# Key blocks of the linear attention's sums projected one tile sooner, context chunks split in the first tile of a chunk

**Profiler page.** The page is one execution under the profiler, slowest core; times in us unless marked ns, Lnnn a source line. Parts: engine busy times, 40 slices in busy tenths (PEclk is TensorE's granted clock), DMA queues, the critical chain, the costliest instruction groups (busy, mean ns, idle before and its releaser), DMA issues.

```text
span 1276.0 us, 28260 instructions
## 1 busy us (share of the span) xinstructions
PE 1190.6 (93%) x10014; PEld 1056.9 (83%) x10014; DVE 879.2 (69%) x1950; ACT 738.2 (58%) x1330; POOL 536.0 (42%) x561
## 2 busy tenths in 40 slices
PE   5999999999877999999999999999999996998888
PEld 4888888888757878888788888887888896887888
DVE  5666666666647888787878878788777644666664
ACT  4656556566555666666576665766666643544432
POOL 2423232233235354463653635535445764633400
PEclk9999999999988999999999999999999998998999
DMA  4211111110031111011001110111001024023000
GB/s 142 75 43 44 53 32 42 54 40 1 2 80 67 49 47 52 1 48 48 19 30 48 48 48 0 48 48 37 11 0 50 18 105 133 2 67 108 1 9 8
DMA packets 42689, 56.12 MB, mean 44 GB/s; under 512 B 3410, under 2 KB 41602, under 8 KB 42626
## 3 DMA queue, kind: packets, MB, share of 16 engines
q1 hardware_dynamic: 41810, 54.23, 13.5%
q10 hardware_dynamic: 816, 1.05, 0.3%
HBM read 54.81 MB, written 0.46 MB: 43 GB/s over the span
## 4 chain that ended last, share of the span: by engine, by line
PE 57%; DVE 7%; DMA 2%; issue 2%; ACT 2%; SPq 1%; POOL 1%; DVEq 0%; ACTq 0%
PE att_bank L104 16%; PE att_bank L106 14%; PE att_bank L105 14%; PE att_bank L1857 6%; PE att_bank L1815 3%; DMA att_raw_n<-in_ctx 1%; DVE att_cn L2112 1%; DVE att_pr L2166 1%; DMA tail_x<-in_x 1%; SPq L1293 1%; DVE tail_full L1431 1%; PE att_bank L1569 1%; DVE tail_hid L1450 0%; PE att_bank L942 0%; PE att_bank L1387 0%
## 5 line engine op out<-in xcount | busy, mean ns | idle before, releaser
L2338 POOL TENSOR_TENSOR att_sq<-att_work,att_sq 128x500 fp32r<-128x500 f32 x90 | 119.8, 1331 | 159.8 <-DVE att_sq L2132 159.8
L2342 POOL TENSOR_TENSOR attention_kk<-att_work,attention_kk 128x500 fp32r<-128x500 f32 x90 | 122.0, 1355 | 153.0 <-DVE attention_kk L2140 153.0
L104 PE MATMUL att_bank<-att_pT,att_cn 125*128 125x448 f32 x384 | 157.1, 409 | 7.2 <-DVE att_pT L2181 6.6
L1995 ACT ACTIVATE att_pr<-att_pr,att_nmx 112x1500 f32<-112x1500 f32 (+1 forms) x96 | 108.5, 1130 | 71.0 <-DVE att_nmx L2169 71.0
L106 PE MATMUL att_bank<-att_pT,att_cn 125*128 125x448 f32 x384 | 140.9, 367 | 0.0
L105 PE MATMUL att_bank<-att_pT,att_cn 125*128 125x448 f32 x384 | 140.4, 366 | 0.0
L2181 DVE TENSOR_TENSOR att_pT<-att_bank,att_pT 125x448 fp32r<-125x448 f32 x192 | 118.1, 616 | 14.5 <-ACT att_pT L2011 14.3
L537 DVE SCALAR_TENSOR_TENSOR attention_kk<-kvs_keys_ps,kvs_bk,attention_kk 64x500 fp32r<-64x500 f32 x96 | 70.9, 738 | 81.5 <-ACT attention_kk L421 79.9
L2166 DVE TENSOR_SCALAR_CACHE_REDUCE att_pr<-att_bank 112x500 f32<-112x500 f32 x192 | 121.7, 675 | 6.3 <-PE att_bank L106 4.9
L1857 PEld LDWEIGHTS att_bank<-all_ident,att_pr 112*125 112x125 f32 x768 | 109.6, 189 | 14.3 <-ACT att_pr L1995 2.3
L292 PE MATMUL kvs_feat<-kvs_f,attention_kk 128*125 128x256 f32 x768 | 112.6, 285 | 6.3 <-DVE attention_kk L537 6.2
(11 more groups left out here) (279 smaller groups left out, 3421.4 us busy)
## 6 DMA issues: line engine op xcount, KB each, us to landing
attention_raw_t<-in_ctxT SPq DMA_DIRECT2D x45, 500.0 KB, 3.9
att_raw_n<-in_ctx SPq DMA_DIRECT2D x16, 750.0 KB
kvs_raw_q<-in_wq SPq DMA_DIRECT2D x8, 256.0 KB, 3.9
tail_wo_raw<-in_wo SPq DMA_DIRECT2D x4, 512.0 KB, 4.4
tail_down_w<-in_down SPq DMA_DIRECT2D x8, 256.0 KB, 4.0
tail_gate_w<-in_gate SPq DMA_DIRECT2D x7, 256.0 KB, 2.9
tail_up_w<-in_up SPq DMA_DIRECT2D x7, 256.0 KB, 3.2
tail_gate_w<-in_gate SPq DMA_DIRECT2D x1, 1760.0 KB, 7.1
```

The source lines that it names most:

```text
L104: nc.tensor.matmul(out, w_lo, x_hi, start=start, stop=False, skip_group_check=True)
L1995: nc.scalar.activation(pr[:, j, keys], pr[:, j, keys], ACT.Exp, scale=-1.0, bias=nmx[:, j:j + 1], accum_out=z[:, 4 * u + j, c:c + 1]).then ...
L2338: nc.gpsimd.tensor_tensor(sq[1][:, i % 2, :], work[:, i % 2, :], sq[0][:, i % 2, :].bitcast(F32), ALU.subtract).then_inc(sq_lo, 1)
L2342: nc.gpsimd.tensor_tensor(kk[:, c, 2 + gi, :], work[:, i % 2, :], kk[:, c, gi, :].bitcast(F32), ALU.subtract).then_inc(k_lo, 1)
```

**Timings so far.**

| what | us |
|---|---|
| median of 3 runs | 1274.75 |
| the profiled execution's own time | 1277.79 |
| its span | 1276.0 |
| TensorE busy, whole span | 1190.6 (93%) |
| TensorE busy in 80 to 288 us (four contexts and more) | 203.18 of 208 |
| VectorE / ScalarE / GpSimd busy in 80 to 288 us | 132.18 / 124.18 / 67.47 |
| TensorE's wait for the query bank, last context (L104 of `project`'s bank <- L565) | 1.5, once |
| ScalarE, mean of one: emptying a feature bank L474 | 0.687 |
| ScalarE, mean of one: root L444 and L446 | 0.628 and 0.668 |
| ScalarE, mean of one: split of the query weights L434 | 0.616 |
| ScalarE, split of a chunk L413; GpSimd, low part L680 | 1.035; 2.344 |

**Reference program.**

```python
# layer 1 cross-attention (linear): sums over the context
k = heads(key, Wk, bk, Sk)                      # key = value = ctx, (8, 1500, 256); 16 heads of 16
v = heads(value, Wv, bv, Sk)
k_prime = relu(einsum('bhnd,fd->bhnf', k, Wkf)) * attention_mask[:, None, :, None]
kv = einsum('bhnf,bhne->bhfe', k_prime, v)
k_sum = sum(k_prime, axis=2)
# layer 0 cross-attention: the queries
q = (hidden_states @ Wq).reshape(B, S, 16, 128)
q = q_norm_w * (q * rsqrt(mean(q * q, axis=-1) + eps))
```

**Change tried.**

`keys_at` says which key block is projected, and emptied, in which tile, on TensorE, ScalarE and VectorE alike. Before, a chunk's two blocks were projected in tiles 0 and 2 of the chunk ahead; after, in tile 3 of the chunk two ahead and tile 1 of the chunk ahead, so one tile sooner: in a context, tiles 1, 3, 5, 7, 9 and 11 in place of 0, 2, 4, 6, 8 and 10. The chunk split goes from the second tile of a chunk to the first (in the first context's first chunk it stays). VectorE still takes the first half of a block in its own tile and the second half in the next, and in the last context it now does so too. The first context has an extra block in tile 0; the last context has three blocks left, in tiles 0, 2 and 4, in place of four in tiles 0, 2, 3 and 5.

```diff
@@ -194,10 +194,10 @@
 
             return slice(n, n + 1) if isinstance(n, int) else bass.ds(n, 1)
 
-        def split_at(i, last, t):
+        def split_at(i, first, last, t):
 
             c, n = divmod(t, TPC)
-            if n != 1 or (last and c > 0):
+            if n != (1 if first and c == 0 else 0) or (last and c > 0):
                 return []
             return [(i, c + 2)] if c + 2 < KC else [(i + 1, c + 2 - KC)]
 
@@ -205,14 +205,15 @@
 
             return [(n, 2 * i + n) for n in range(2) if t - after == ((0, 3) if last else (4, 8))[n]]
 
-        def keys_at(i, last, t):
+        def keys_at(i, first, last, t):
 
             c, n = divmod(t, TPC)
             if last:
-                return {0: [(i, 1, 0)], 2: [(i, 1, 1)], 3: [(i, 2, 0)], 5: [(i, 2, 1)]}.get(t, [])
-            if n not in (0, 2):
-                return []
-            return [(i, c + 1, n // 2)] if c + 1 < KC else [(i + 1, 0, n // 2)]
+                return {0: [(i, 1, 1)], 2: [(i, 2, 0)], 4: [(i, 2, 1)]}.get(t, [])
+            if n % 2 == 0:
+                return [(i, 1, 0)] if first and t == 0 else []
+            m = c + (1 if n == 1 else 2)
+            return [(i, m, (3 - n) // 2)] if m < KC else [(i + 1, m - KC, (3 - n) // 2)]
 
         def run_peeled(eng, step):
             step(0, True, False)
@@ -380,7 +381,7 @@
                             add(i - 1, NG - 1)
                     if t == 4 and not first:
                         turn(i - 1)
-                    for which in keys_at(i, last, t):
+                    for which in keys_at(i, first, last, t):
                         keys(*which)
                     if last and t > FIRST_KEYS_AT:
                         key_mean(t - FIRST_KEYS_AT - 1)
@@ -485,7 +486,7 @@
                         square(h, k)
                     for k, h in queries_at(i, last, t, ROOT_AT[last]):
                         root(h, k)
-                    for which in split_at(i, last, t):
+                    for which in split_at(i, first, last, t):
                         split(*which)
                     if first and t == 1:
                         split_heads(0)
@@ -610,11 +611,11 @@
                                             ALU.max).then_inc(kp_high, 1)
                     if t == 4 and not first:
                         read_blocks(i - 1)
-                    if not last and t > 0:
-                        for which in keys_at(i, last, t - 1):
+                    if t > 0 or not first:
+                        for which in keys_at(i, first, last, t - 1) if t > 0 else [(i, 1, 0)]:
                             keys(*which, (1,))
-                    for which in keys_at(i, last, t):
-                        keys(*which, (0, 1) if last else (0,))
+                    for which in keys_at(i, first, last, t):
+                        keys(*which, (0,))
                     if last and t > FIRST_KEYS_AT:
                         key_normalise(t - FIRST_KEYS_AT - 1)
                     if last and t in (7, 8):
```

**Outcome.** Run time went up by 4.6%.

The changed kernel takes 1333.31 us (median of 4 runs, 1332.74 to 1335.19) against 1274.87 us before, a ratio of 1.0462 with a 95% interval of 1.0443 to 1.048: 58.4 us slower. The forecast was slower, 1306 us, and no more than 1318. The profiled execution has a span of 1331.1 us, 55.1 more than before. The first layer's first score matmul, which ends the stage, starts at 423.4 us in place of 366.5: all of it, 56.9 us, is in the stage of the sums.

What follows compares the result with a forecast made beforehand. The prediction took TensorE to set the pace in the stage of the sums: 1274.75 + 29 + 12 + 1 - 8 gave about 1309 us, stated as 1306 us for possible slack, range 1290 to 1318.

Steps and rivals of the forecast that it cites:

- The wait for the mean of squares: Stage of the sums: TensorE stands some 2.1 us for the squares' chain, twice in each of seven contexts, 29 us.
- The wait for tile 0's feature bank: TensorE waits for ScalarE, busy in tile 11, to empty tile 0's features: 1.7 us, seven times, 12 us.
- The credit for the removed wait: Feature matmuls' 6.2 us wait for VectorE's second key write goes, plus query bank and 1 us elsewhere: some 8 us off.
- The 1.5 us for the query bank in the last context: Part of the 8 us saving: earlier block projection removes about 1.5 us of TensorE's query-bank wait in the last context.
- The first context, where keys, chunk split and weight split meet in tile 1: Three pieces of work meeting in the first context's tile 1 may add 1 to 2 us.
- the sum: Whole kernel: 1274.75 + 29 + 12 + 1 - 8, about 1309 us.
- slack: Some added waiting may overlap with unseen slack, so the figure given was 1306 us rather than about 1309.
- The road to the other side: Other bank waits hide both new waits, only the 8 us come off: 1267 us; faster by over 0.2%, chance 0.07.

**Why the forecast had the direction and missed the size.**

The main cause of the slowdown: the change puts the key blocks into the odd tiles, where ScalarE also squares the projected queries, and ScalarE writes the key block first. These writes wait for matmuls at the end of TensorE's tile, so the square, its rounding and its subtraction come after them, and TensorE, which wants the mean of squares in the next tile, stands 2.1 us, two times in a context: 30.0 us in all, and behind nine of these 14 waits its clock falls to half. With the squares put ahead of the key writes, and nothing else undone, the kernel took 1287.1 us in place of 1333.3.

- The wait for the mean of squares was forecast from durations as 2.1 us, 14 times, 29 us. Measured: 2.10 us, 30.0 us in all. Right, in mechanism and size: the square's input was ready 6 us before the square began behind the key writes. The Trainium skill, "PSUM — Partial Sum Buffer", section "Engine vs sequencer instructions", says "ScalarE/VectorE/GpSimdE queues are strict FIFO". The trace agrees: with that input ready, ScalarE sat idle for 2.79 us in front of the key writes.
- The wait for tile 0's feature bank, which ScalarE empties behind key writes, root and weight split, was forecast as 1.7 us seven times, 12 us. Measured: 1.55 us six times, 9.3 us. The mechanism was right; at the seventh place, the start of the last context, TensorE waited for the key bank instead. With the key writes put last in the tile, this wait and that for the mean of squares were gone.
- The credit for the removed wait was forecast as 8 us. The feature matmuls' wait for VectorE's key write did go (6.2 us before, 0.2 after), and so did 2.7 us in front of the additions into the sums. The 1.5 us for the query bank in the last context did not: that bank's waits grew to 5.2 us, because the root is behind the key writes too; with the key writes last in the tile they were 0.5.
- The first context, where keys, chunk split and weight split meet in tile 1, was forecast as 1 to 2 us, and nothing was put down for the last. Measured: one wait of 1.5 us behind just these three in the first context, as forecast. Not forecast: waits for the key bank rose from 1.1 to 6.5 us, 1.9 of them in the first context, where blocks stand in tiles 0 and 1, and 3.9 in one wait at the last context's start, where two blocks now stand in neighbouring tiles (11 and 0) and VectorE's second half of the first is held behind the normalising, which waits for the root. With the key writes last they were 4.5 us.
- The step that failed is the sum: it had no term for TensorE's clock. The rows before showed 1.00 in this stage, and the sum priced each new wait at its length alone. The clock fell to 0.50 behind ten of the waits (144.2 to 146 us, for one), at some 1.5 us a fall, and the stage lost 15.0 us beyond all the waits. With the waits filled by matmuls whose result is thrown away, the chains behind them as long as ever and the clock at 1.00 in 80 to 340 us, 13.3 us came back.

So waits of 41.9 us stand against the 34 of the sum, plus 15.0 of clock. The waits alone would have given some 1317 us, inside the stated 1290 to 1318; it is the missing clock term that took the time out of it. The figure given, 1306, had been set below the sum of 1309 for slack that the runs did not show. The road to the other side, that neither wait shows and some 1267 us come out, did not come about in the changed kernel; but such a gain can be had: with the key writes last in each tile the same earlier projection took 1264.3 us against 1276.4 for the kernel before, a ratio of 0.9901 (0.9874 to 0.9928).

**What to carry to other kernels.**

When work on an in-order engine is moved to another slot, list what else that engine does in the new slot, and put what a bottleneck engine waits for next ahead of what waits for the bottleneck itself; here the same earlier projection lost 58 us with the key writes first and gained 12 with them last. And where TensorE runs nearly without gaps at full clock, price a new wait above its length: in this kernel 41.9 us of new waits brought some 15 us of slower matmuls with them.

**What was not expected of the hardware.**

The clock's behaviour did not go by the length of the wait. In the changed kernel it fell to 0.50 behind nine of 14 waits of 2.1 us and stayed at 1.00 behind the other five (193.1 us, for one) and behind all six of 1.55 us (172.0 to 173.6 us, for one). With the first kind filled with matmuls, it fell behind five of the six of 1.55 us (0.68 and 0.50 in 122 to 126 us, after a wait that ended at 120.98). A wait of 1.86 us for the key bank in the first context left it at 1.00 in the changed kernel; behind the same wait it fell to 0.50 or 0.51 with the squares put first, with the key writes put last and with the waits filled (32 to 34 us). What decides it can't be told from these rows.
